# Third-layer sums over d on ScalarE, in 32 pieces with the rectifying, in place of one VectorE reduction

## The edit

For pairs 0 to 14 the third layer's rectifying is 32 activations of 16 columns, one for each sample, each of which also writes the sum of its outputs to `zt`. Their 15 reductions on DVE are gone. The last pair keeps one activation of 512 columns and its reduction. PE's third layer now waits for the last of the 32 pieces where it waited for the one rectifying, since they read the PSUM bank that PE overwrites; ACT no longer waits for DVE to have reduced `y[2]`.

```diff
             def relu2(p):
                 act.wait_ge(prod_used, first2(p) + TS)
-                if not (isinstance(p, int) and p < 1):
-                    act.wait_ge(reduced[2], p)
+                for r in range(ROWS):
+                    summed = nc.scalar.activation(y[2][:, DIM * r:DIM * r + DIM], acc[2][:, DIM * r:DIM * r + DIM],
+                                                  ACT.Relu, accum_out=zt[:, 2, bass.ds(p, 1), r])
+                summed.then_inc(reduced[2], 1)
+
+            def relu2_last(p):
+                act.wait_ge(prod_used, first2(p) + TS)
                 nc.scalar.activation(y[2][:], acc[2][:], ACT.Relu).then_inc(relued[2], 1)
...
             relu2(last - 1)
-            relu2(last)
+            relu2_last(last)
...
-            layer1(0, 1, {4: ((2, 0),)})
+            layer1(0, 1, {})
...
             with dve.Fori(0, ROUNDS) as i:
                 for n in range(3, 3 + SLOTS):
                     p = pair(i, n)[0]
-                    layer1(i, n, {4: ((2, p - 2),)})
+                    layer1(i, n, {})
                     layer2(i, n - 1, {3: ((0, p + 1),), 6: ((1, p),)})
             last = PAIRS - 1
-            layer1(ROUNDS, 3, {4: ((2, last - 2),)})
+            layer1(ROUNDS, 3, {})
...
                 products(first2(last) + t, t, xrep[1], yrep2[1])
-                if t == 2:
-                    reduce_d(2, last - 1)
...
             def layer2(p, group=None):
                 if not (isinstance(p, int) and p < 1):
-                    pe.wait_ge(relued[2], p)
+                    pe.wait_ge(reduced[2], p)
...
-            pe.wait_ge(relued[2], last)
+            pe.wait_ge(reduced[2], last)
```

More of the change, by code:

```diff
@@ L449, in reduce_d @@
             def reduce_d(n, p):
-                dve.wait_ge(relued[n], p + 1)
+                dve.wait_ge(relued[n], 1 if n == 2 else p + 1)
                 nc.vector.tensor_reduce(zt[:, n, bass.ds(p, 1), :].rearrange("u o r -> u (o r)"),
@@ L684, in mlp_last @@
                         mm.then_inc(h1_parts if c else z2_left, 1)
-                pe.wait_ge(relued[2], PAIRS)
+                pe.wait_ge(relued[2], 1)
                 for k in range(MLP1 // P):
```

## The program it belongs to

```python
e = jnp.stack([tbl_0[ids[:, 0]], ..., tbl_31[ids[:, 31]]], axis=1)   # (1024, 32, 16)
x0 = xk = e
for W in (W0, W1, W2):
    xk = jax.nn.relu(jnp.einsum('bmd,bhd,mhk->bkd', x0, xk, W))
    outs.append(jnp.sum(xk, axis=2))
z = jnp.concatenate(outs, axis=1)
...
h = jnp.concatenate([z, dense_ctx], axis=1)
h = jnp.maximum(h @ W_top1 + b_top1, 0.0)
h = jnp.maximum(h @ W_top2 + b_top2, 0.0)
y = h @ W_top3
```

## The kernel as it stood

| | |
|---|---|
| time, median of 3 runs | 686.62 us (685.72 to 689.97) |
| the profiled execution: time, span | 685.03 us, 683.2 us |
| TensorE clock granted, mean | 0.965 |
| PE busy | 624.9 us (91%), 3452 matmuls |
| DVE busy | 597.4 us (87%), 319 instructions |
| ACT busy | 117.9 us (17%), 249 instructions |
| DVE reductions (L451) | x48, 32.8 us, mean 682 ns |
| chain that ended last, by engine | PE 66%; DVE 16%; issue 9%; DMA 5%; ACT 2% |

### Its profile

The page is one execution under the profiler, slowest core; times in us unless marked ns, Lnnn a source line. Parts: engine busy times, 40 slices in busy tenths (PEclk is TensorE's granted clock), DMA queues, the critical chain, the costliest instruction groups (busy, mean ns, idle before and its releaser), DMA issues.

```text
span 683.2 us, 9198 instructions
## 1 busy us (share of the span) xinstructions
PE 624.9 (91%) x3452; PEld 240.7 (35%) x3452; DVE 597.4 (87%) x319; ACT 117.9 (17%) x249; POOL 446.1 (65%) x261
## 2 busy tenths in 40 slices
PE   5783969499999999998999999999999999999997
PEld 2231323133323433343433433344333433342324
DVE  1272946499999999999899999999999999999993
ACT  0200202020202130201212130202121120210101
POOL 6777888888888888888888888888888000000000
PEclk9787889699999999999999999999999999999999
DMA  5558740519192735647191826556381909273200
GB/s 181 131 162 299 222 107 5 130 34 325 29 303 88 244 141 164 227 104 283 35 321 39 294 90 211 181 144 240 91 298 42 338 5 299 80 266 107 64 12 1
DMA packets 58433, 108.26 MB, mean 158 GB/s; under 512 B 15649, under 2 KB 24721, under 8 KB 58402
## 3 DMA queue, kind: packets, MB, share of 16 engines
q1 hardware_dynamic: 30578, 70.86, 29.0%
q10 hardware_dynamic: 19632, 34.85, 17.7%
q0 software_dynamic: 8192, 2.11, 3.2%
HBM read 72.42 MB, written 2.10 MB: 109 GB/s over the span
## 4 chain that ended last, share of the span: by engine, by line
PE 66%; DVE 16%; issue 9%; DMA 5%; ACT 2%; ACTq 1%; POOL 1%; DVEq 0%
PE banks L605 45%; DVE prod L427 14%; PE banks L547 9%; PE banks L531 5%; DMA yrep<-y 4%; PE banks L551 2%; DVE zt L451 2%; PE banks L624 1%; PE banks L616 1%; ACTq L286 1%; POOL emb L178 1%; ACT squares L310 1%; DMA ids_sb<-in_ids 0%; PE banks L631 0%; DMA emb<-in_table,rows_sb 0%
## 5 line engine op out<-in xcount | busy, mean ns | idle before, releaser
L427 DVE TENSOR_TENSOR prod<-xrep,yrep 128x2048 f32<-128x2048 f32 x247 | 549.2, 2288 | 33.8 <-DMA yrep<-y 29.8
L605 PE MATMUL banks<-prod,w_sb 128*64 128x512 f32 x2048 | 474.1, 604 | 41.1 <-DVE prod L427 38.9
L178 POOL DMA_INDIRECT emb<-in_table,rows_sb x256 | 445.3, 1740 | 78.0 <-issue 77.7
L605 PEld LDWEIGHTS banks<-prod,w_sb 128*64 128x64 f32 x2048 | 143.5, 138 | 325.1 <-issue 269.3
L299 ACT ACTIVATE squares<-banks 128x512 f32<-128x512 f32 x120 | 62.0, 603 | 103.9 <-PE banks L531 103.9
L547 PE MATMUL banks<-squares,w_sb 128*64 128x512 f32 x256 | 73.5, 616 | 4.3 <-ACT squares L310 4.3
L451 DVE TENSOR_REDUCE zt<-y 128x512 f32 (+1 forms) x48 | 32.8, 682 | 18.8 <-ACT y L313 5.2
L531 PE MATMUL banks<-emb,pick_sb 32*128 32x256 f32 (+1 forms) x544 | 38.0, 394 | 3.4 <-DMA emb<-in_table,rows_sb 3.4
L531 PEld LDWEIGHTS banks<-emb,pick_sb 32*128 32x128 f32 x544 | 24.5, 188 | 30.6 <-issue 29.6
L547 PEld LDWEIGHTS banks<-squares,w_sb 128*64 128x64 f32 x256 | 18.8, 140 | 42.1 <-issue 39.8
L325 ACT ACTIVATE y<-banks 128x512 f32<-128x512 f32 x15 | 9.0, 600 | 133.0 <-PE banks L551 116.0
(11 more groups left out here) (42 smaller groups left out, 65.1 us busy)
## 6 DMA issues: line engine op xcount, KB each, us to landing
xrep<-x_scratch SPq DMA_DIRECT2D x124, 512.0 KB, 7.1
yrep<-y ACTq DMA_DIRECT2D x124, 256.0 KB, 7.5
emb<-in_table,rows_sb POOLq DMA_INDIRECT x256, 3.3
x_scratch<-emb SPq DMA_DIRECT2D x32, 64.0 KB
xrep<-x_scratch SPq DMA_DIRECT2D x8, 256.0 KB, 3.9
w_sb<-in_w ACTq DMA_DIRECT2D x2, 512.0 KB, 5.5
feat<-zt SPq DMA_DIRECT2D x46, 16.0 KB
wt_sb<-in_wt ACTq DMA_DIRECT2D x1, 512.0 KB
```

The lines of the kernel that those rows point to most:

```text
L178: nc.gpsimd.indirect_dma_start(emb[slot][:, j * DIM:j * DIM + DIM], None, table, bass.IndirectOffsetOnAxis(ap=rows_sb[:, JS * p + j:JS * p ...
L427: nc.vector.tensor_tensor(prod[t % RING][:], xr[:, t:t + 1, :].to_broadcast([P, SS, COLS]), yr[:], ALU.mult).then_inc(prod_ready, 1)
L605: mm = nc.tensor.matmul(to[UNITS * c:UNITS * c + UNITS, :], w[:, t, s, :], prod[t % RING][:, s, HALF * c:HALF * c + HALF], start=(t == 0 a ...
```

## On the chip

The kernel now needs 3.3% more time.

The changed kernel takes 710.54 us (median of 4 runs, 706.35 to 712.99) against 686.49 us before (4 runs, 685.72 to 689.97): 24 us, or 3.3% slower, ratio 1.0331 with a 95% interval of 1.0291 to 1.0372.

The account below looks back on a forecast made before the run. PE and DVE were taken as nearly full, with ScalarE looped with PE. 686.6 us plus 86 of waits between pairs, plus 10.6 before the last layer 2, less 7 of DVE relief, gave 776 us, range 718 to 860.

Parts of the forecast that it names:

- ScalarE is in a loop with PE though only 17% busy: After a pair's layer 2: ScalarE rectifies, then squares the first group of sums; only then may PE form the second group.
- The cost of a piece, 0.35 us: Each 16-column activation on ScalarE: 0.19 us by the line, plus writing the sum out; 0.35 us apiece, 11.2 us a rectifying.
- The prediction's alternative of about 711 us: ScalarE's pieces at 0.19 us each, 6.1 us a rectifying, would give a kernel time of about 711 us.
- the prediction's own sum: Whole kernel: 686.6 + 86 (7.0 us waits between pairs, 13 times) + 10.6 (last layer 2) - 7 (DVE) = 776 us.
- Slack of 4.2 us: Between pairs, ScalarE's rectifying has about 4.2 us before PE waits; 11.2 us of pieces leave about 7.0 us of waiting.
- 0.4 us of waits for DVE that would go: Between pairs: 0.4 us of PE's waits for DVE disappear, taken off the 7.0 us wait.
- DVE's relief, 7 us: On DVE, 15 reductions of 0.68 us removed, 10 us at most; some 7 us come back from the lighter load.
- Both nearly full: Middle of the run: PE and DVE both nearly full, DVE showing one gap of 0.30 us in the stretch read.
- The wait before the last layer 2: PE, which waited 0.70 us there, now waits for the whole rectifying, 10.6 us more.
- The way to a time that wasn't slower: 32 pieces overlap into 4.2 us, DVE returns 9 us, the end costs 4: 681 us; faster 0.02, within 1% 0.04.
- no change: Whole kernel: time within 1% of before, chance 0.04.

## Review

### Why the prediction was right in its direction and wrong in its size

**The main cause of the 24 us** is the pieces' place in ScalarE's queue: ahead of the next pair's squares, and for pair 14 ahead of the last layer 2. With ScalarE's order altered so that the pieces stand behind the squares, the kernel took 691.3 us, 19 less, with all 480 pieces in it; with pair 14 put back alone (one activation of 512 columns and its reduction) it took 701.9, 8.7 less; with both, 686.4, the time of before.

**That ScalarE is in a loop with PE though only 17% busy: right.** The prediction said that PE may form the second group of pair sums only when the first is squared, and that the pieces stand before that. PE waited for those squares 12 times (13 were forecast), 18.0 us in all, and not once before the change.

**The cost of a piece, 0.35 us: this is the step that failed, by more than half.** It was a line through activations of 512 and 128 columns (0.19 us at 16), and about as much again for writing the sum out. The trace has 0.157 us for both instructions of a piece together, 5.03 us for 32 and not 11.2. The line alone, 0.19 us without the sum's instruction, was already above the two together, so it was no lower bound: the start-to-start time doesn't continue the slope of larger activations. The prediction's alternative of about 711 us for 0.19 us a piece lies next to the measured 710.5 by luck. By the prediction's own sum such a piece gives 686.6 + 19.5 + 5.5 - 7 = 705 us, and the real piece was shorter still; nor was either time inside the stated range, which began at 718. The Trainium skill (ScalarE: Activation LUTs, section "What ACT_TABLE_LOAD costs") states that an activation with immediate scale and bias takes 186 ns + 0.833 ns a column and that back-to-back ones overlap by about 93 ns. An estimate from that page of the Trainium skill for 16 columns is 199 ns for the row, and 106 ns from one start to the next. The first row of a piece, 0.18 us, is near the former; the trace has the next activation 0.157 us behind, with the instruction for the sum between the two.

**Slack of 4.2 us, and so (piece time - 4.2) of waiting a pair: right in kind, a little too generous.** Put through the prediction's own sum, the true 5.0 us would give 0.4 us a pair, 4.4 at the last layer, 7 back, and a time of about 690 us. The kernel took 710.5. Four things were missing or wrong, and they would have made the forecast some 20 us too low had the piece been sized right:

- An ordinary pair's wait was 1.0 to 1.5 us and not 0.4. The sum took off 0.4 us of waits for DVE that would go; they didn't (0.37 and 0.27 us still stand at the end of layer 2, as before the change). The ten ordinary pairs came out 10.9 us longer, where 0.4 us in each of 13 makes 5.
- After each return of ScalarE's loop it stood still 1.7 to 1.8 us, right behind the pieces, where the slack was already used up. PE waited 3.3 and 3.4 us there. The two pairs with a return came out 7.9 us longer than before the change. With the loop written out the kernel took 701.8 us, 7.8 us less by the ratios to the kernel before (1.0217 against 1.0331). In the traces these two pairs are 6.0 us shorter by it; another 2.4 us went at the end of the kernel, where the clock was higher in that run.
- The clock. Behind the stops of 3.3, 3.4 and 5.5 us PE was granted 0.65 to 0.66 over 5 us, and 0.53 in the last 8.7. The last layer 2 up to the perceptron took 13.0 us where it had taken 11.6, and from the last rectifying to the end 10.4 where it had been 8.0. With pair 14 put back alone the clock at the end was 0.98 and 8.7 us were gone: 4.8 of wait, 1.4 and 2.3 of clock make 8.5. But that the 2.3 belong to pair 14 isn't shown: with ScalarE's loop written out the stop before the last layer 2 was the same, 5.5 us, and the last 8.7 us ran at 1.00. What made the end slow stays open. The Trainium skill (TensorE: Matmul & The Clock Gate, Part 1) says that the gate passes half or all of the clock pulses by how busy PE has been recently; the three stretches behind stops agree (0.65 to 0.66); whether the low end has the same cause, no run here shows.
- DVE's relief, 7 us, isn't in the pace at all. With the 15 reductions left out and no pieces put in, the kernel took 683.6 us against 687.6, and the pairs read in the middle kept their 34.81 and 39.66 us. The removed reduction stood in the middle of layer 1, where PE also does layer 0 and is the slower: there DVE runs ahead until its four buffers are full, and the 0.7 us saved came back as 0.8 us more of waiting for a buffer (1.14 us in a pair where it had been 0.30). In the pairs read PE waits for DVE only at the end of layer 2 (0.37 and 0.27 us), and the two reductions there were not touched. "Both nearly full" was read from averages; the stretch decides. The Trainium skill (Perfetto Trace Analysis, section "Optimizing Scalar/DVE Operations") says that offloading to ScalarE may make sense where DVE is saturated; at 87% busy DVE looked saturated, and in the part relieved it wasn't, as it waited there for buffers.

**The wait before the last layer 2: right in place, half in size for the same reason.** The whole rectifying was to stand on PE's path there, 10.6 us more than before; 4.8 came (5.5 where 0.7 had been).

**How the errors add.** The piece was taken 0.19 us too dear: 6.2 us x 13 pairs and 6.2 at the end, some 86 us too much. Against this about 21 us were left out: 5 in the ordinary pairs, 8 behind the loop's returns, 4 of clock in the last layer 2 and the end, and 5 of relief, of which 2 came where 7 were forecast.

**Where the time lies.** Between the two profiled executions (spans of 683.2 and 708.7 us) the starts of the rectifyings on ScalarE divide the 25.5 us so: 0.3 before the first of the twelve pairs, 10.9 in ten ordinary pairs, 7.9 in the two with a loop return, 2.1 less from there to pair 14's third layer, 6.2 for the last layer 2 (4.8 of wait, 1.4 of slower work) and 2.3 at the end. The single runs don't add up to such a list: moving the pieces gave 19.3 us and putting pair 14 back 8.7, 28 together, while both edits at once gave 24.2. With the pieces moved, pair 14 was worth 4.9.

**The way to a time that wasn't slower** was to be pieces fitting into 4.2 us. They missed it by 0.8 us only, so that rival was far nearer than the 0.06 it was given together with "no change". The run in which the pieces stand behind the squares is in effect that case, and took 691.3 us, 0.3% above the kernel before by its ratio.

### What to carry to other kernels

Before work is moved to an engine that is mostly idle, look at what stands behind it in that engine's queue and who waits for that: here moving the same 480 pieces took away 19 of 24 us, since in the other place ScalarE had 4 us to spare after them. Price the engine to be relieved in the stretch that is relieved: where it runs ahead into full buffers, time taken off it turns into waiting. And don't extend a line through large instructions to a tiny one: give the smallest one seen as an upper bound, and let the range reach well below the line.

### What the runs showed of the hardware that wasn't expected

- An activation of 16 columns with a sum over its outputs is two instructions, and both together start every 0.157 us, less than the 0.26 us step of 128 columns without a sum. Their rows grow from 0.18 us to 0.46 us along a run of 32 while the step stays the same, so 480 pieces show 159 us in rows for 75 us of time.
- ScalarE's loop returned without a gap with 12 activations a pair in its body (19 where the perceptron runs) and with 1.7 to 1.8 us of gap when four groups of 32 pieces were in it; with the loop written out there is no gap. What in the return makes it is open.
- After a stop of PE of 3.3 us the next 5 us ran at 0.66 of the clock; around the end of the one of 5.5 us (672.8 to 678.3) the clock was 0.66 from 675 to 680 us and 0.65 from 680 to 685. The waits of 1.0 and 1.5 us at 372, 412 and 449 us were followed by 1.00. A low last stretch (0.53, and 0.56 with the pieces moved) was seen only in executions with the 5.5 us stop, but one execution with that stop (the loop written out) ended at 1.00.
